# Two routed expert layers: three parts of unequal size in place of two halves

**Profile.** One profiled execution on the slowest core, in us unless ns is written; L12 is line 12 of the kernel. 1 busy time (PEld: TensorE's weight loads), 2 busy tenths in 40 slices (PEclk: granted clock), 3 DMA queues, 4 the chain that ended last, 5 costly groups with the idle time before them and its releaser, 6 DMA issues. The chain is left out here.

```text
span 4989.6 us, 78356 instructions
## 1 busy us (share of the span) xinstructions
PE 3977.8 (80%) x22959; PEld 2469.2 (49%) x22959; DVE 2735.4 (55%) x8220; ACT 2227.9 (45%) x5351; POOL 1147.5 (23%) x1640
## 2 busy tenths in 40 slices
PE   7999994888883999579999999983377776586593
PEld 4555551333332555346666666641367676264352
DVE  0566665334432223246666666647499998364363
ACT  2555653333341333144544454441377776243241
POOL 0333330000003312312222222210411112311633
PEclk8999997678776999789999999995699999797796
DMA  3300000222110211110000000001111111100232
GB/s 117 106 0 0 0 0 4 57 46 57 47 20 25 60 43 53 41 51 1 1 1 1 1 1 1 1 11 34 50 48 48 48 48 40 38 2 7 84 88 68
DMA packets 253298, 167.82 MB, mean 34 GB/s; under 512 B 125649, under 2 KB 232578, under 8 KB 252162
## 3 DMA queue, kind: packets, MB, share of 16 engines
q1 hardware_dynamic: 216194, 109.34, 7.8%
q0 software_dynamic: 20736, 48.07, 3.2%
q10 hardware_dynamic: 16128, 7.35, 0.5%
HBM read 108.25 MB, written 71.09 MB: 36 GB/s over the span
## 5 line engine op out<-in xcount | busy, mean ns | idle before, releaser
L2600 ACT ACTIVATE spl_line<-spl_hn,spl_dicept,spl_dslope 128x128 f32<-128x128 f32 x1008 | 399.9, 480 | 90.7 <-ACT spl_y L2588 56.3
L2559 PE MATMUL psum<-spl_table,spl_part 128*128 128x128 f32 x3584 | 440.1, 283 | 0.0
L2559 PEld LDWEIGHTS psum<-spl_table,spl_part 128*128 128x128 f32 x3584 | 430.8, 200 | 0.2 <-issue 0.2
L2655 DVE SCALAR_TENSOR_TENSOR spl_part<-spl_hn,spl_line 128x128 f32<-128x128 f32 x1792 | 370.9, 282 | 0.1
L1778 PE MATMUL psum<-at_both 128*128 128x128 f32 (+2 forms) x1536 | 329.7, 358 | 0.2 <-DVE at_bent L1899 0.2
L1096 DVE TENSOR_REDUCE at_qk<-psum 128x2 f32<-128x742 f32 x192 | 178.5, 931 | 266.6 <-PE psum L958 265.5
L438 POOL TENSOR_SCALAR at_probs<-at_probs,at_inverse 128x371 f32<-128x371 f32 x384 | 219.6, 594 | 393.7 <-DVE at_inverse L594 393.7
L1922 POOL TENSOR_SCALAR at_probs<-at_probs,at_inverse 128x128 f32<-128x128 f32 (+2 forms) x384 | 194.3, 519 | 466.9 <-DVE at_inverse L1886 459.4
L1778 PEld LDWEIGHTS psum<-at_both 128*128 128x128 f32 x1536 | 246.0, 190 | 111.0 <-issue 56.1
L555 ACT ACTIVATE at_probs<-at_probs,at_negmax 128x371 f32<-128x371 f32 x384 | 228.9, 597 | 157.3 <-DVE at_negmax L583 157.3
L1815 ACT ACTIVATE at_both<-psum 128x256 f32<-128x256 f32 (+2 forms) x192 | 114.7, 597 | 402.3 <-DVE at_both L1864 402.3
(11 more groups left out here) (406 smaller groups left out, 8636.0 us busy)
## 6 DMA issues: line engine op xcount, KB each, us to landing
ex_xs<-part_x SPq DMA_DIRECT2D x224, 64.0 KB, 1.9
part_y<-ex_y SPq DMA_DIRECT2D x224, 64.0 KB
flat_qkv<-at_tok SPq DMA_DIRECT2D x48, 256.0 KB, 2.0
at_flat<-flat_qkv SPq DMA_DIRECT2D x96, 100.0 KB, 2.4
part_x<-in_zeros SPq DMA_DIRECT2D x4, 1792.0 KB, 15.8
sorted_x<-in_zeros SPq DMA_DIRECT2D x4, 1792.0 KB, 35.2
spl_xs<-sorted_x SPq DMA_DIRECT2D x112, 64.0 KB, 1.7
sorted_y<-spl_y ACTq DMA_DIRECT2D x112, 64.0 KB, 1.5
```

What stands on the lines that cost most here:

```text
L2559: mm = nc.tensor.matmul(Y[k % 2][:, 0:P], part[:, k % 2, g, :], table[:, k, P:2 * P], start=(at == 0), stop=(at == GRID - 1))
L2600: nc.scalar.activation(line[:, k % 2, g, :], hn[:, k % 2, :], ACT.Identity, scale=dslope[:, k % 2, g:g + 1], bias=dicept[:, k % 2, g:g + 1 ...
L2655: nc.vector.scalar_tensor_tensor(out=part[:, j, g, :], in0=hn[:, j, :], scalar=g / GRID, in1=line[:, j, g, :], op0=ALU.is_ge, op1=ALU.mult ...
```

**Timings so far.**

| what | us |
|---|---|
| median of 3 executions | 4991.09 (4987.57 to 4994.03) |
| the profiled execution, its time | 4991.38 |
| its span in the trace | 4989.6 |
| first routed stage, first scatter to last addition | 1561.6 to 2130.6 |
| second routed stage, the same | 4600.2 to 4970.8 |
| TensorE busy, whole span | 3977.8 (80%) |
| VectorE busy, whole span | 2735.4 (55%) |
| GpSimd busy, whole span | 1147.5 (23%) |
| mean granted clock of TensorE | 0.887 of full speed |

**Task.**

```python
def _L1_ffn_ref(x, Wg, W, V, W2):
    gate_logits = jnp.einsum('bsd,de->bse', x, Wg)
    topv, topi = jax.lax.top_k(gate_logits, K)
    w = jax.nn.softmax(topv, axis=-1)
    gw = jnp.sum(w[..., None] * jax.nn.one_hot(topi, E, dtype=x.dtype), axis=-2)
    for e in range(n_experts):
        h = jax.nn.silu(jnp.einsum('bsd,df->bsf', x, W[e])) * jnp.einsum('bsd,df->bsf', x, V[e])
        y = y + gw[..., e:e + 1] * jnp.einsum('bsf,fd->bsd', h, W2[e])
```

**Patch.** The 48 tiles are split into three parts, 8/32/8 in the first routed layer and 12/24/12 in the second. A part's number of blocks follows from its tiles by the same rule as before: 24 + 72 + 24 in the first, 32 + 56 + 32 in the second, 120 in each where 112 were. Part 0's tiles are mixed beside part 1's blocks, part 1's beside part 2's as far as they fit, the rest after the last block. The tables are cleared in pieces of 8 x 128 rows (31 transfers) in place of 28 x 128 (8 transfers). The core of the diff:

```diff
-PARTS = 2
-PART_TILES = NTILE // PARTS
-PART_COLS = 2 * PART_TILES
-PART_BLOCKS = -(-(2 * PART_TILES * P + E8 * (P - 1)) // P)
-MOE_BLOCKS = PARTS * PART_BLOCKS
+PARTS = 3
+FIRST_PARTS, LAST_PARTS = (8, 32, 8), (12, 24, 12)
+
+def part_starts(sizes):
+    return tuple(sum(sizes[:h]) for h in range(len(sizes) + 1))
+
+def part_blocks(sizes):
+    return tuple(-(-(2 * tiles * P + E8 * (P - 1)) // P) for tiles in sizes)
...
         over = sb("over", [P, PARTS * E8, max(moe.parts)])
...
-        LATE = 20
+        LATE = (20, 10) if biased else (8, 8)
+        starts, blocks = part_starts(moe.parts), part_blocks(moe.parts)
+        bases = part_starts(blocks)
+        MOE_BLOCKS = bases[-1]
...
+        MIX = {bases[h + 1] + LATE[h] + j: starts[h] + j for h in range(PARTS - 1) for j in range(moe.parts[h])
+               if bases[h + 1] + LATE[h] + j < (bases[h + 2] if h + 2 < PARTS else MOE_BLOCKS)}
+        LEFT = [i for i in range(NTILE) if i not in MIX.values()]
...
             for h in range(PARTS):
-                for j in range(h * PART_COLS, (h + 1) * PART_COLS):
+                for j in range(2 * starts[h], 2 * starts[h + 1]):
                     nc.gpsimd.indirect_dma_start(
                         chip.part_x[h], bass.IndirectOffsetOnAxis(ap=moe.row[:, j:j + 1], axis=0),
                         moe.xtok[:, j // 2, :], None).then_inc(scattered[h], 16)
-            pool.wait_ge(scattered[1], before_scatters + 16 * PART_COLS)
+            for h in range(PARTS):
+                pool.wait_ge(scattered[h], scatters_landed[h])
             for h in range(PARTS):
                 for k in range(R):
-                    pool.wait_ge(stored[k], 16 * (h + 1) * PART_BLOCKS // R)
-                for j in range(PART_COLS):
-                    col = h * PART_COLS + j
+                    pool.wait_ge(stored[k], 16 * len(range(k, bases[h + 1], R)))
+                for j in range(2 * starts[h], 2 * starts[h + 1]):
                     nc.gpsimd.indirect_dma_start(
-                        fetched_rows(h)[:, j, :], None, chip.part_y[h],
-                        bass.IndirectOffsetOnAxis(ap=moe.row[:, col:col + 1], axis=0)
-                        ).then_inc(fetched[col // 2 // GROUP], 16)
+                        fetched_rows(j // 2, j % 2), None, chip.part_y[h][0:blocks[h] * P, :],
+                        bass.IndirectOffsetOnAxis(ap=moe.row[:, j:j + 1], axis=0)
+                        ).then_inc(fetched[j // 2 // GROUP], 16)
...
-            for g in range(PART_TILES // GROUP, NCH):
-                for k in range(GROUP):
-                    mix(g * GROUP + k)
-                add_group(g)
+            for i in LEFT:
+                mix(i)
+                if i % GROUP == GROUP - 1:
+                    add_group(i // GROUP)
...
-CLEAR_ROWS = 28 * P
+CLEAR_ROWS = 8 * P
```

More of the change, by code:

```diff
@@ L1126 @@
 QGELU = 1.702
-PARTS = 2
-PART_TILES = NTILE // PARTS
-PART_COLS = 2 * PART_TILES
-PART_BLOCKS = -(-(2 * PART_TILES * P + E8 * (P - 1)) // P)
-MOE_BLOCKS = PARTS * PART_BLOCKS
+PARTS = 3
[4 more added lines that the diff above has]
+    return tuple(-(-(2 * tiles * P + E8 * (P - 1)) // P) for tiles in sizes)
+PART_ROWS = tuple(P * max(pair) for pair in zip(part_blocks(FIRST_PARTS), part_blocks(LAST_PARTS)))
 def dispatch_stage(nc, chip, name, xn, w_router, b_router, moe):
@@ L1154, in dispatch_stage @@
         count = sb("count", [P, PARTS, E8])
-        over = sb("over", [P, PARTS * E8, PART_TILES])
+        over = sb("over", [P, PARTS * E8, max(moe.parts)])
         nblk = sb("nblk", [P, PARTS, E8])
@@ L1159, in dispatch_stage @@
         low = sb("low", [P, PARTS, E8])
+        starts, most = part_starts(moe.parts), max(moe.parts)
         before = sb("before", [P, PARTS])
@@ L1198, in _ @@
                 mm.then_inc(x_turned, 1)
-            pe.wait_ge(filled, 4)
+            pe.wait_ge(filled, 3 + PARTS)
             pe.wait_ge(step, SCAN_DONE)
-            last = upto_t[:, :, :].rearrange("p e (h j) -> p h e j", h=PARTS)[:, :, :, PART_COLS - 1]
-            nc.tensor.matmul(chip.bank[2][:, 0:PARTS * E8], ones_bf[:, :], last).then_inc(counted, 1)
             for h in range(PARTS):
-                cols = slice(h * PART_COLS, (h + 1) * PART_COLS)
-                out = chip.bank[h][:, 0:E8 * PART_COLS]
+                last = 2 * starts[h + 1] - 1
+                mm = nc.tensor.matmul(chip.bank[7][:, h * E8:(h + 1) * E8], ones_bf[:, :], upto_t[:, :, last:last + 1])
+            mm.then_inc(counted, 1)
+            for h in range(PARTS):
+                cols = slice(2 * starts[h], 2 * starts[h + 1])
+                out = chip.bank[h][:, 0:E8 * 2 * moe.parts[h]]
                 nc.tensor.matmul(out, ones_bf[:, :], upto_t[:, :, cols], start=True, stop=False)
@@ L1208, in _ @@
             pe.wait_ge(step, DIAG_DONE)
-            nc.tensor.matmul(chip.bank[7][:, 0:P], chip.average[:, :], diag[:, :]).then_inc(spread, 1)
+            nc.tensor.matmul(chip.bank[7][:, P:2 * P], chip.average[:, :], diag[:, :]).then_inc(spread, 1)
         @block.gpsimd
@@ L1216, in _ @@
             pool.wait_ge(filled, 3)
-            nc.gpsimd.memset(not_first[:, :, :].rearrange("p e (h j) -> p (e h) j", h=PARTS)[:, :, 0:1],
-                             0.0).then_inc(filled, 1)
+            for h in range(PARTS):
+                nc.gpsimd.memset(not_first[:, :, 2 * starts[h]:2 * starts[h] + 1], 0.0).then_inc(filled, 1)
         @block.scalar
@@ L1254, in _ @@
             assert at[0] == ONE_DONE
-            dve.wait_ge(filled, 4)
+            dve.wait_ge(filled, 3 + PARTS)
             flat = "p e j -> p (e j)"
@@ L1263, in _ @@
             both = "p h e -> p (h e)"
-            then(nc.vector.tensor_copy(count[:, :, :].rearrange(both), chip.bank[2][:, 0:PARTS * E8]))
-            cm = [P, PARTS * E8, PART_TILES]
+            then(nc.vector.tensor_copy(count[:, :, :].rearrange(both), chip.bank[7][:, 0:PARTS * E8]))
+            cm = [P, PARTS * E8, most]
             then(nc.vector.tensor_tensor(over[:, :, :], count[:, :, :].rearrange(both).unsqueeze(2).broadcast_to(cm),
-                                         chip.multiples[:, 0:PART_TILES].unsqueeze(1).broadcast_to(cm), ALU.is_gt))
+                                         chip.multiples[:, 0:most].unsqueeze(1).broadcast_to(cm), ALU.is_gt))
             then(nc.vector.tensor_reduce(nblk[:, :, :].rearrange(both), over[:, :, :], AX.X, ALU.add))
@@ L1273, in _ @@
             then(nc.vector.tensor_tensor(end[:, :, :].rearrange(both), end[:, :, :].rearrange(both),
-                                         chip.part_base[:, :], ALU.add))
+                                         moe.base, ALU.add))
             then(nc.vector.tensor_scalar(low[:, :, :], end[:, :, :], chip.index[:, 0:1], None, ALU.is_le))
@@ L1278, in _ @@
             then(nc.vector.tensor_reduce(expert_of[:, :], before[:, :], AX.X, ALU.add))
-            then(nc.vector.tensor_tensor(expert_of[:, :], expert_of[:, :], chip.part_shift[:, :], ALU.add))
+            then(nc.vector.tensor_tensor(expert_of[:, :], expert_of[:, :], moe.shift, ALU.add))
             then(nc.vector.tensor_scalar(diag[:, :], chip.ident[:, :], expert_of[:, 0:1], None, ALU.mult))
@@ L1288, in _ @@
             for h in range(PARTS):
-                cols = slice(h * PART_COLS, (h + 1) * PART_COLS)
+                cols = slice(2 * starts[h], 2 * starts[h + 1])
+                wide_part = [P, E8, 2 * moe.parts[h]]
                 dve.wait_ge(ranked, h + 1)
                 then(nc.vector.tensor_tensor(
-                    ranked_key[:, :, cols], chip.bank[h][:, 0:E8 * PART_COLS].rearrange("p (e j) -> p e j", e=E8),
-                    offset[:, h, :].unsqueeze(2).broadcast_to([P, E8, PART_COLS]), ALU.add))
+                    ranked_key[:, :, cols], chip.bank[h][:, 0:E8 * 2 * moe.parts[h]].rearrange("p (e j) -> p e j", e=E8),
+                    offset[:, h, :].unsqueeze(2).broadcast_to(wide_part), ALU.add))
             then(nc.vector.tensor_tensor(ranked_key[:, :, :], ranked_key[:, :, :], one_t[:, :, :], ALU.mult))
@@ L1297, in _ @@
             dve.wait_ge(spread, 1)
-            then(nc.vector.tensor_scalar(moe.expert[:, :], chip.bank[7][:, 0:P], float(P), None, ALU.mult))
+            then(nc.vector.tensor_scalar(moe.expert[:, :], chip.bank[7][:, P:2 * P], float(P), None, ALU.mult))
 def routed_stage(nc, chip, name, moe, F, biased):
@@ L1316, in routed_stage @@
         y = sb("y", [P, R, P])
-        ytok = sb("ytok", [P, PART_COLS, P])
+        ytok = sb("ytok", [P, NTILE, P])
         mixed = sb("mixed", [P, GROUP, P])
@@ L1321, in routed_stage @@
         scattered, fetched = chip.scattered, chip.fetched
-        before_scatters = moe.rounds * 16 * PART_COLS
-        before_fetches = moe.rounds * 16 * 2 * GROUP
+        scatters_landed = [moe.scatters_before[h] + 16 * 2 * moe.parts[h] for h in range(PARTS)]
+        group_landed = 16 * 2 * GROUP * moe.round
         turned = sem("turned")
@@ L1343, in routed_stage, with part_of, fetched_rows @@
```

(53 more changed lines are left out.)

**After the run.** Change in run time: -1.8%.

The kernel with three parts took 4900.26 us (median of 4 executions, 4896.21 to 4906.10), the kernel before 4992.2 us (4 executions, 4987.57 to 4994.03). The ratio is 0.9819, with a 95% interval of 0.9804 to 0.9834: 92 us or 1.8% less. The profiled execution took 4898.67 us, its span is 4896.9 us, 92.7 less than that of before.

The account below looks back on a forecast made before the run. GpSimd's scatters and fetches were taken to bound each routed stage's head and tail, blocks the middle (TensorE in the first stage); 4991 - 51 - 38 + 2 = 4904 us, range 4892 to 4925.

Parts of the forecast that it names:

- 51 + 38 - 2 = 87: Whole kernel: net 51 us gained in the first routed stage, 38 us in the second, 2 us lost in dispatch.
- The head: Front of each routed stage: blocks wait for fewer scatters, 41 us less in the first, 30 us in the second.
- The tail: End of each routed stage: fewer last fetches, 40 us less in the first, 30 us in the second.
- Eight more blocks per stage: Blocks of each routed stage: eight added ones cost 30 us in the first, 17 us in the second.
- Ten more tiles mixed beside blocks in the second stage: Second stage's blocks: ten more tiles at 0.8 us of VectorE each, 5 us taken as showing.
- Dispatch: Each dispatch: three more DVE steps and products cost about 1 us each time.
- The clearing in 31 pieces: Clearing of the tables: far from the path.
- The middle part's scatters make no new wait: Part 1's scatters: 102 us against about 115 in the first stage; 91 us, just in time, in the second.
- The sum itself: Whole kernel: 4991 - 51 - 38 + 2 = 4904 us.
- take the gain back: Rival: part 1's scatters or fetches cancel head and tail gains, 47 us of blocks remain, about 5038 us; slower given 0.02.

Follow-up runs that it names:

- equal thirds: Three parts of 16/16/16 tiles in both stages, against the changed kernel's 8/32/8 and 12/24/12; 4958.64 us, ratio 0.9914 to the kernel before.

**Why the prediction was right, and what it missed.**

The main cause: at both ends of each routed stage GpSimd's indirect DMAs (scatters in front, fetches behind) stand alone on the path, 1.27 and 1.26 us apart, and the change leaves 16 (first stage) or 24 (second) of them there instead of 48. That took 40.7 + 40.2 us off the ends of the first stage and 30.6 + 30.0 us off those of the second, 141.5 us in all. Against it stand 53.0 us for the blocks between the two ends, of which there are 120 a stage instead of 112, and 1.8 us in dispatch. What is left, 86.7 us, is what the prediction added up (51 + 38 - 2 = 87), and most of the 92.7 us between the two traces.

- The head, from the first scatter to the first load of block rows. The prediction took 32 fewer scatters at 1.27 us as 41 us, and 24 fewer as 30. Measured 40.7 and 30.6. With parts of 8/16/24 tiles, where only the head is short, heads of 16 scatters took 21.6 and 21.9 us and the tails stayed at 65 us. Right.
- The tail, from the first fetch of the last part to the last addition. Predicted 40 and 30 us, measured 40.2 and 30.0 (fetches start 1.26 us apart). With 24/16/8 tiles only the tail was short, and took 25.1 and 24.9 us. Right, and head and tail are independent gains.
- Eight more blocks per stage, because each part must leave room for every expert to round up to 128 rows. Predicted 30 and 17 us, paid in full. The two halves with 60 blocks each instead of 56 measured 30.8 and 18.0 us. Right.
- Ten more tiles mixed beside blocks in the second stage, taken as 5 us out of 8 us of VectorE work. Two halves with 60 blocks each, 24 tiles mixed beside blocks, took 261.0 us for the second stage's blocks, and the changed kernel, with 34, 265.2: 4.2 us for ten. Right.
- Dispatch, about 1 us each: measured 1.0 and 0.7. The clearing in 31 pieces costs nothing: the next attention layer starts at 860.5 us against 860.7 before.
- The middle part's scatters make no new wait. Not quite. In the first stage none shows. In the second the prediction set 72 x 1.27 = 91 us against a first block due at 35 + 64 = 99, and called that just in time. In the trace, counted from the first scatter, the 72nd began at 91.7 and landed at 94.8, and its rows were due at about 93, as the head was 32 us and not 35 and the loads run three blocks ahead: the load of the middle part's first block went out at 4640.84, while the loads before it are 1.8 to 2.2 us apart and the last of them left at 4637.04, so it is some 1.8 us late. The eight blocks around it ran at 2.09 us instead of 1.97, about 1 us in sum. That last landing took 3.07 us, where the one that the blocks waited for took 2.23 before the change.
- The sum itself, 4904 us, came out about 4 us too high, no more than the executions of one kernel differ (4896 to 4906). What it left out is that not everything outside the two stages and their dispatch keeps its time. Those stretches were 5.9 us shorter in the trace of after (3.6 before the first dispatch, 2.3 between the stages). The change adds no work there but the finer clearing. The spread of that part is of this size in other kernels too: with 8/16/24 tiles the first dispatch began at 1525.2 us, 12 us later than in the changed kernel, although the attention layer ahead of it had begun 1.5 us earlier (859.0 against 860.5). The second half of that layer, in the changed kernel first, in the 8/16/24 kernel second (the first bracket behind TensorE's busy time counts its products; the last three figures are its granted clock, the DMA share and GB/s):

```profile
1190.00:1510.00 320.00, 269.87 (x1471) 111.06 (x1463) 123.79 (x163) 142.85 (x199) 14.40 (x36) 0.82 0.17 37
```

```profile
1190.00:1510.00 320.00, 271.40 (x1416) 111.08 (x1417) 118.70 (x159) 132.29 (x186) 13.85 (x35) 0.76 0.17 37
```

TensorE is as busy in both, but with a mean granted clock of 0.82 it gets through 1471 products, with 0.76 through 1416. Before the change that window had 0.80. That the 5.9 us are a matter of the clock as well fits this, but is not shown.

Why did the middle part not take the gain back? In the first stage its 64 fetches (80 us) run beside the last part's blocks (92 us from the landing of the middle part's last store to that of the last part's), and GpSimd then waited another 12 us for the last store. In the second stage the margin at the front is gone: the chain of waits runs along 72 scatters, to 4637.75, before it enters the blocks. A smaller first part there needs a smaller middle one: with 8/16/24 tiles the second stage's head was 21.9 us and its blocks took 260.3, so no new wait showed. That kernel kept the long tail of 65 us; a short head there with a tail below 35 us was not tried.

The Trainium skill bears on two readings. The page "Perfetto Trace Analysis", in "DMA Instruction — SWDGE (GPSIMD)", says that the profiler's end of such an instruction is the moment when the descriptors are written, not when the data have moved. The trace agrees: the 72nd scatter's instruction, begun at 4637.75, lasts 0.97 us, and its rows had landed 3.07 us after its start. The page "DMA: Bandwidth & Descriptors", in "Anatomy of one DMA — SWDGE (gpsimd) path", fits one DMA issued from GpSimd as about 2.0 us fixed plus its bytes at 436 GB/s, by which 64 KB would take an estimated 2.15 us. The traces have 2.23, 2.41 and 3.07 us, from start to landing, for one on which the blocks or the last mixes wait. The ones ahead of it cost 1.27 us each, as the next is begun before the last has landed; the measured pitch is what counts here.

**What to carry to other kernels.**

When a helper engine's work in front of and behind a pipeline stands alone on the path, read its pitch from the timeline and count the operations of the first and the last part: only those are exposed, so make the outer parts small and the middle one large, as far as the middle part's own operations still fit beside its neighbours. Price the added padding with the pace of the stage; here 16 added blocks took back 49 of 141 us, and equal thirds, at the same price, gained only half as much at the first stage's ends. A sum by stretches can be good to 1 us where the change acts while the whole kernel wanders by 5 to 12 us elsewhere, so compare the stretch before a theory is judged by the total.

**What the runs showed of the hardware.**

- GpSimd's indirect DMAs, 128 rows of 512 bytes each, keep their pitch to about 1% whether the chip is otherwise idle or busy: 96 scatters start over 121.0 us in the first stage with blocks running beside most of them, and over 121.1 us before; in the second stage over 122.1 to 123.1 us in all six kernels, however early the blocks began.
- The blocks in turn aren't slowed by them in the first stage: TensorE was busy 79.1 of 80 us beside 63 fetches, at full granted clock, and 120 blocks took 472 to 473 us in all five kernels that have as many.
- Nor in the second: in the kernel before, between 4787 and 4824 us, TensorE was busy 36.3 of 37 us beside 30 fetches, and blocks were stored every 1.94 to 1.98 us (means of eight), against 1.94 to 2.04 ahead of the fetches. It is the mixing that slows them there: with a tile mixed beside each block, one was stored every 2.36 to 2.52 us.
- The mean granted clock of one unchanged attention layer differed between traces, 0.76 to 0.82 in the same 320 us, and in the two traces with these values the stage behind it began 12 us apart.
